# Attention's small matmuls get a fixed operand, and part of the one-hot strips goes through a DRAM table

**Trace summary.** The page is one execution under the profiler, slowest core; times in us unless marked ns, Lnnn a source line. Parts: engine busy times, 40 slices in busy tenths (PEclk is TensorE's granted clock), DMA queues, the critical chain, the costliest instruction groups (busy, mean ns, idle before and its releaser), DMA issues. The chain is left out here.

```text
span 6261.8 us, 149363 instructions
## 1 busy us (share of the span) xinstructions
PE 4717.4 (75%) x58935; PEld 3294.4 (53%) x58935; DVE 3616.6 (58%) x3920; ACT 2090.1 (33%) x5585; POOL 3076.3 (49%) x2864
## 2 busy tenths in 40 slices
PE   1555776777496958999848899867987889666764
PEld 1444665666353434444427888864544444356664
DVE  5877998888502046666667766771002000289997
ACT  0222225777200018988846655650000000000000
POOL 0000005888464717777615555544371636057775
PEclk9666998889798969999977777877998899789998
DMA  5886665777597929888824544436895989356664
GB/s 150 259 252 215 235 234 221 288 288 287 205 363 255 362 83 351 331 318 328 316 97 187 187 167 151 184 125 240 317 358 200 328 311 354 123 178 230 233 233 144
DMA packets 526191, 1516.56 MB, mean 242 GB/s; under 512 B 70918, under 2 KB 382280, under 8 KB 459208
## 3 DMA queue, kind: packets, MB, share of 16 engines
q1 hardware_dynamic: 433226, 1355.76, 59.8%
q0 software_dynamic: 65856, 102.87, 5.0%
q10 hardware_dynamic: 26656, 51.39, 2.2%
HBM read 1084.81 MB, written 425.00 MB: 241 GB/s over the span
## 5 line engine op out<-in xcount | busy, mean ns | idle before, releaser
L211 POOL DMA_INDIRECT gate_b<-mv_rows,mv_idx x1568 | 1780.8, 1136 | 517.0 <-issue 480.9
L1406 PE MATMUL ps_h<-ring,h 128*128 128x512 bf16 (+1 forms) x4116 | 865.4, 364 | 191.1 <-DMA ring<-adjT_s 151.1
L1406 PEld LDWEIGHTS ps_h<-ring,h 128*128 128x128 bf16 x4116 | 388.7, 100 | 635.7 <-issue 274.5
L3018 POOL TENSOR_TENSOR g_msg<-g_msg 128x455 f32<-128x455 f32 x343 | 470.4, 1378 | 395.1 <-DVE g_msg L2869 395.0
L2988 ACT ACTIVATE g_msg<-g_psg,g_expw 128x64 f32<-128x64 f32 x2401 | 532.1, 361 | 338.5 <-PE g_psg L2941 322.8
L1456 DVE COPY high<-ps_h 128x512 f32<-128x512 f32 x42 | 29.1, 692 | 1001.9 <-PE ps_l L1411 1001.9
L3277 POOL TENSOR_TENSOR q_msg<-q_msg 128x448 f32<-128x448 f32 x343 | 488.2, 1433 | 156.3 <-DVE q_msg L3188 156.3
L1445 ACT COPY low<-ps_l 128x448 f32<-128x448 f32 x42 | 22.4, 532 | 1613.9 <-PE ps_l L1411 1613.9
L841 POOL IOTA f_spare_i<- 128x8 int32 x1 | 0.1, 134 | 915.5 <-POOLq L106 915.5
L1411 PE MATMUL ps_l<-ring,h 128*64 128x448 bf16 x4116 | 445.4, 356 | 0.0
L196 POOL DMA_DIRECT2D mv_rows<-gate_d x196 | 111.4, 568 | 569.6 <-issue 485.7
(11 more groups left out here) (383 smaller groups left out, 10066.1 us busy)
## 6 DMA issues: line engine op xcount, KB each, us to landing
ring<-adjT_s SPq DMA_DIRECT2D x196, 1568.0 KB, 11.2
ring<-adj_s SPq DMA_DIRECT2D x98, 1568.0 KB, 11.1
adj_s<-m_strip SPq DMA_DIRECT2D x49, 1568.0 KB
adjT_s<-m_strip SPq DMA_DIRECT2D x49, 1568.0 KB
g_rows<-src_hot SPq DMA_DIRECT2D x49, 1568.0 KB, 10.6
g_rowd<-dloc_d SPq DMA_DIRECT2D x49, 1568.0 KB, 6.9
q_rows<-src_hot SPq DMA_DIRECT2D x49, 1568.0 KB, 6.6
q_gates<-gate_b SPq DMA_DIRECT2D x343, 224.0 KB, 3.2
```

The costliest lines, as they stand in the source:

```text
L211: nc.gpsimd.indirect_dma_start(gate_b, bass.IndirectOffsetOnAxis(ap=mv_idx[:, b, k:k + 1], axis=0), mv_rows[:, b, k * D:(k + 1) * D], None ...
L1406: nc.tensor.matmul(sums(ps_h[:, bank, h], h), h3[:, k, 0:P], moving(t, h), start=k == 0, stop=k == NT - 1)
L3018: nc.gpsimd.tensor_tensor(msg[:, b, 2, :], msg[:, b, 1, :], upper(b, 1), ALU.subtract).then_inc(last, 1)
```

**Starting point.**

| what | value |
|---|---|
| median time of three runs | 6240.73 us (6235.69 to 6282.45) |
| profiled execution: its time, its span | 6263.53 us, 6261.8 us |
| attention, 200 us of it (3600 to 3800): TensorE, VectorE, ScalarE, GpSimd busy | 186.31, 131.81, 114.45, 105.73 us |
| the same 200 us: matmuls of `spread_of` (49 a block) | 490 |
| last network, 200 us of it (5700 to 5900): units of GpSimd (7 a block), copies of finished blocks | 101, 14 |
| adjacency, 157 us of it (1252 to 1409): TensorE, VectorE, ScalarE, GpSimd busy | 119.62, 139.01, 113.84, 136.45 us |
| HBM over the span | 241 GB/s |

**Reference program.**

```python
# attention: nodes h, edges src -> dst
edges = h[src] @ We + We_b
logits = mish(edges @ Ws + Ws_b + h[dst] @ Wr + Wr_b) @ Wa
unnorm = exp(logits - segment_max(logits, dst)[dst])
weights = unnorm / segment_sum(unnorm, dst)[dst]
x = x + segment_sum(weights * edges, dst)
# last network
x_t, e_t = mlp(layernorm_relu(x)), mlp(edge_attr)
out = h + segment_sum(x_t[src] * e_t, dst)
x = x + layernorm(out)
```

**Patch.** In `build_blocks` VectorE copies three of the 14 units in place of four. In attention the table of largest logits is laid out by target block, ScalarE copies the part of a block into a fixed buffer `g_near` ahead of it, and the 49 matmuls of `ends_of` read that buffer; two pieces of VectorE's work move by one or two units; and once a block the last ten of the 25 groups of the target strip are stored in a new DRAM table `dst_hot`. The last network loads these ten groups, and VectorE makes only the first fifteen.

```diff
@@ -140,6 +140,8 @@
     dloc_d = dram("dloc_d", (NT, NT, P), BF16)
     lrow_d = dram("lrow_d", (NT, NT, P), F32)
     src_hot = dram("src_hot", (NT, P, NT * P), BF16)
+    KEPT = 15
+    dst_hot = dram("dst_hot", (NT, P, (NT2 // GP - KEPT) * P * GP), BF16)
     xt_d = dram("xt_d", (NP, D), F32)
     lin_d = dram("lin_d", (EP,), F32)
     wgt_d = dram("wgt_d", (EP,), F32)
@@ -856,7 +858,7 @@
 
         UNIT = 7
         UNITS = 2 * NT // UNIT
-        ON_DVE = (7, 9, 11, 13)
+        ON_DVE = (8, 10, 12)
         with ExitStack() as c:
             def sb(name, shape, dt=BF16):
                 return c.enter_context(nc.sbuf_tensor(name, shape, dt))
@@ -2716,7 +2718,8 @@
                         nc.scalar.copy(h3[:, :, part * D:(part + 1) * D], t_sb[:]).then_inc(e_cut, 1)
                     for k, (lo, hi) in enumerate(strips):
                         act.wait_ge(turned, len(strips) + k + 1)
-                        nc.scalar.copy(top_v[:, lo * NT:hi * NT], ps[:, k, 0:(hi - lo) * NT]).then_inc(raised, 1)
+                        by_block = top_v[:].rearrange("p (d s) -> p s d", s=NT)[:, lo:hi, :]
+                        nc.scalar.copy(by_block, ps[:, k, 0:(hi - lo) * NT].rearrange("p (s d) -> p s d", d=NT)).then_inc(raised, 1)
                     act.wait_ge(e_cut, 4)
                     nc.scalar.copy(h3[:, :, 2 * D:3 * D], t_sb[:]).then_inc(e_cut, 1)
 
@@ -2741,6 +2744,7 @@
             msg = sb("g_msg", [P, RG, 3, U * C1])
             outs = sb("g_outs", [P, 2, 3, C1])
             expw = sb("g_expw", [P, 2, NT])
+            near = sb("g_near", [P, NT, 4], BF16)
             shift = sb("g_shift", [P, NT])
             best = sb("g_best", [P, NT])
             lack = sb("g_lack", [P, NT])
@@ -2754,11 +2758,12 @@
             tops = ps_m[:, 0, 0:4 * NT].rearrange("p (n a) -> p n a", a=4)
             wide = ps_m[:, 1, 0:3 * NT].rearrange("p (n a) -> p n a", a=3)
             at_end = logits[:].rearrange("p (d s) -> p d s", s=NT)
-            pl, iv, picks_d, hots, ends, chain, maxed, spread, shifted, exped, gath, scaled, rest, last, scat, outed, summed, fin = (
-                sem(f"g_{n}") for n in ("pool", "iota_s", "picks_d", "hots", "ends", "chain", "maxed", "spread", "shifted",
+            pl, iv, nears, picks_d, hots, ends, chain, maxed, spread, shifted, exped, gath, scaled, rest, last, scat, outed, summed, fin = (
+                sem(f"g_{n}") for n in ("pool", "iota_s", "nears", "picks_d", "hots", "ends", "chain", "maxed", "spread", "shifted",
                                         "exped", "gathered", "scaled", "rest", "last", "scattered", "outed", "summed", "fin"))
             rows_in = [sem(f"g_rows{b}") for b in range(2)]
             rowd_in = sem("g_rowd_in")
+            hot_out = [sem(f"g_hot_out{b}") for b in range(3)]
 
             def upper(b, part):
                 return msg[:, b, part, :].bitcast(BF16).rearrange("p (f k) -> p f k", k=2)[:, :, 1]
@@ -2805,15 +2810,25 @@
                                 sp.wait_ge(gath, chunk(i, J))
                                 sp.nop(nofuse=True)
                             row_s(i, J + 1)
+                            hot_kept(i, J + 1)
                             if not (isinstance(i, int) and number(i, J) == NT - 2):
                                 sp.wait_ge(spread, number(i, J, 2))
                                 sp.nop(nofuse=True)
                                 dst_row(i, J + 2)
+                    def hot_kept(i, J):
+                        sp.wait_ge(hots, number(i, J, 1) * 2)
+                        sp.nop(nofuse=True)
+                        line = dst_hot[bass.ds(number(i, J), 1)].rearrange("a p f -> p (a f)")
+                        sp.dma_start(line, hot[J % 3][:, KEPT:NT2 // GP].rearrange("p g v k -> p (g v k)")) \
+                            .then_inc(hot_out[J % 3], 16)
                     row_s(0, 0)
                     dst_row(0, 0)
                     sp.wait_ge(spread, 1)
                     dst_row(0, 1)
+                    hot_kept(0, 0)
                     all_blocks(sp, step)
+                    for b in range(3):
+                        sp.wait_ge(hot_out[b], 16 * ((NT + 2 - b) // 3))
 
                 @block.vector
                 def _(dve):
@@ -2829,6 +2844,7 @@
 
                         if not (isinstance(i, int) and number(i, J) < 3):
                             dve.wait_ge(scat, chunk(i, J - 2))
+                            dve.wait_ge(hot_out[J % 3], i * 64 + 16 * (J // 3))
                         col = ids[:, bass.ds(number(i, J), 1), 0, :].rearrange("p a (g k) -> p (a g) k", k=GP)[:, pairs]
                         shape = [P, pairs.stop - pairs.start, P, GP]
                         nc.vector.tensor_tensor(hot[J % 3][:, pairs], iota_v[:].unsqueeze(1).to_broadcast(shape),
@@ -2876,14 +2892,14 @@
                             elif J > 0:
                                 remainder(i, J - 1, U - 1)
                             if more:
-                                if u == 1:
-                                    pick_d(i, J + 1)
                                 if u == 2:
                                     peaks_of(i, J + 1)
+                                if u == 3:
+                                    pick_d(i, J + 1)
                                 if u == 5:
                                     shift_of(i, J + 1)
                             if after:
-                                if u == 3:
+                                if u == 4:
                                     hots_of(i, J + 2, slice(0, 12))
                                 if u == 6:
                                     hots_of(i, J + 2, slice(12, NT2 // GP))
@@ -2910,10 +2926,9 @@
                         pe.wait_ge(hots, number(i, J, 1) * 2)
                         if not (isinstance(i, int) and number(i, J) == 0):
                             pe.wait_ge(maxed, number(i, J))
-                        own = peak[:].rearrange("p (s d) a -> p d s a", d=NT)
+                        pe.wait_ge(nears, number(i, J, 1))
                         for n in range(NT):
-                            rows = own[:, bass.ds(number(i, J), 1), n, :].rearrange("p d a -> p (d a)")
-                            mm = nc.tensor.matmul(tops[:, n, :], hot[J % 3][:, n // GP, :, n % GP], rows, start=True, stop=True,
+                            mm = nc.tensor.matmul(tops[:, n, :], hot[J % 3][:, n // GP, :, n % GP], near[:, n, :], start=True, stop=True,
                                                   skip_group_check=True)
                         mm.then_inc(ends, 1)
 
@@ -2976,6 +2991,13 @@
                         act.wait_ge(shifted, number(i, J, 1))
                         nc.scalar.activation(expw[:, J % 2, :], shift[:], ACT.Exp).then_inc(exped, 1)
 
+                    def nearest(i, J):
+                        if not (isinstance(i, int) and number(i, J) == 0):
+                            act.wait_ge(ends, number(i, J))
+                            act.nop(nofuse=True)
+                        mine = peak[:].rearrange("p (d s) a -> p d (s a)", s=NT)[:, bass.ds(number(i, J), 1), :]
+                        nc.scalar.copy(near[:].rearrange("p s a -> p (s a)"), mine.rearrange("p d f -> p (d f)")).then_inc(nears, 1)
+
                     def scale(i, J, u):
                         b = (J * U + u) % RG
                         if u == 0:
@@ -2998,11 +3020,14 @@
 
                     def step(i, J, more):
                         for u in range(U):
+                            if u == 0 and more:
+                                nearest(i, J + 1)
                             scale(i, J, u)
                             if u == 4 and J > 0:
                                 put(i, J - 1)
                             if u == 6 and more:
                                 expo(i, J + 1)
+                    nearest(0, 0)
                     expo(0, 0)
                     all_blocks(act, step)
                     put(*LAST)
@@ -3113,6 +3138,7 @@
                 sem(f"q_{n}") for n in ("pool", "pieces", "hots", "gathered", "product", "rest", "last", "scattered", "outed",
                                         "summed"))
             rows_in = [sem(f"q_rows{b}") for b in range(2)]
+            hots_in = [sem(f"q_hots_in{b}") for b in range(2)]
             gates_in = [sem(f"q_gate{b}") for b in range(RG)]
             gate_rows = gate_b[0:SLOTS].rearrange("(n p s) d -> n p (s d)", p=P, s=NT)
 
@@ -3140,6 +3166,11 @@
                     def row(i, J):
                         line = src_hot[bass.ds(i * 4 + J, 1)].rearrange("a p s -> p (a s)")
                         sp.dma_start(rows[:, J % 2, :], line).then_inc(rows_in[J % 2], 16)
+
+                    def strip(i, J):
+                        line = dst_hot[bass.ds(i * 4 + J, 1)].rearrange("a p f -> p (a f)")
+                        sp.dma_start(hot[J % 2][:, KEPT:NT2 // GP].rearrange("p g v k -> p (g v k)"), line) \
+                            .then_inc(hots_in[J % 2], 16)
 
```

(16 more changed lines are left out.)

**After the run.** New time over old: 0.9642, so faster.

The changed kernel took 6028.6 us (median of three runs, 6024.86 to 6032.91) against 6240.73 us, a ratio of 0.9642 with a 95% interval of 0.9577 to 0.9706. That is faster, by 212 us and not by the 326 us of the forecast, and outside its range, which ended at 6010 us. The profiled executions are 238.6 us apart (spans of 6261.8 and 6023.2 us), since that of before lies near the upper end of its runs. Three stages explain this difference. Each is measured from the start of its first instruction to the end of its last in the two traces.

A forecast was written before the change was run, and what follows sets the result against it. TensorE was taken to bound attention, with VectorE next, and VectorE the last network. The terms summed to 6241 - 260 - 65 - 10 = 5906 us; likeliest 5915 us with some waits kept, range 5850 to 6010 us.

The forecast's parts named there:

- TensorE sets attention's period, and the register address makes 49 matmuls slow: Attention: TensorE, busy 186 of 200 us, sets the period; 49 register-addressed matmuls fall from 6.43 us to about 1.4.
- 5.3 us saved in each of 49 blocks: Attention: the fixed buffer shortens each block's period by 5.3 us in 49 blocks, 260 us in all.
- The end, 14.3 us: Attention: expected period near 14.3 us after the change, with VectorE's 13.2 us of work as the limit.
- The start, 19.6 us: Attention: period before the change of about 19.6 to 20 us a block, set by TensorE.
- TensorE would need some 12 us a block: Attention: after the change TensorE needs some 12 us a block, and VectorE with 13.2 us becomes the limit.
- The clock would rise with fewer slow matmuls: Attention: mean granted clock, 0.77 before, rises with fewer slow matmuls and gives another microsecond or two.
- The copy on ScalarE and the strip's store hide: Attention: the small copy on ScalarE and the store of the strip hide.
- The last network, 65 us: Last network: ten groups fewer on VectorE, 1.46 us a block, the load taking back little; 1.3 us in 49 blocks.
- The adjacency, 10 us: Adjacency: the unit moved from VectorE to ScalarE gives perhaps 10 us.
- The slower rival: Attention gains nothing; last network's load adds 2.8 us a block against 1.46 saved: about 6306 us. Slower by over 1%: 0.02.

**Why the prediction was right in its direction and wrong in its size.**

**The main cause of the measured time.** Of the 239 us between the two traces (212 us by the medians), 145 come from attention, whose blocks run in 773 us in place of 918. Two parts of the change make this. With the fixed buffer alone attention takes 855 us (63 less, and the whole kernel 58 us less): the 49 small matmuls take 1.4 us in place of 6.43 in each of 24 looped blocks. With VectorE's two pieces moved as well it takes 773 us (another 82): the comparison of the row of targets no longer stands at the head of VectorE's queue while its DMA is under way (25.5 us of waits in 22 blocks became none), nor does VectorE wait for the matmuls behind it (32.3 us in the same blocks). The rest is the adjacency (44 us in the traces; 36 us by the medians when run alone) and the last network's shorter comparison (49 us).

**TensorE sets attention's period, and the register address makes 49 matmuls slow: right for the looped blocks.** The buffer alone brought their period from 19.6 to 17.3 us. It took 5 us from TensorE in each, so beyond the first 2.3 us another wait was in the way, VectorE's for the row of targets, which the forecast did not count.

**"5.3 us saved in each of 49 blocks": the step that failed.** It was 19.6 minus 14.3 us a block, and both ends were off.

- The end, 14.3 us, was the larger error. The forecast took VectorE's 13.2 us of work from the kernel before as a floor that would stay. It didn't: the changed kernel's blocks take 773/49 = 15.8 us, with VectorE busy for 726/49 = 14.8 us of each. This is 1.5 us x 49 = 73 us of the missing gain. The cause is not that the slow matmuls are gone: with the buffer alone VectorE's work stayed at 654 us, 13.3 us a block. It grew to 726 us when VectorE's pieces were moved. In the new order three remainders follow one another, GpSimd's three subtractions queue up behind them, and VectorE's operations with two inputs from SBUF fall into these and wait. With GpSimd's subtraction cut to 8 columns (one run) the same VectorE instructions took 534 us in place of 726, 10.9 us a block, and attention 687 us in place of 773. So the 13.2 us of the kernel before held some 2 us of such waiting already: its remainders took 887 ns, and 632 with GpSimd's subtractions short. The timeline of the changed kernel shows one such meeting (start, us, engine, line, operation); the remainder, 0.62 us by itself, takes 1.37 us while GpSimd's runs, and ends 0.5 us after it:

```profile
3699.82 2.42 POOL L3043 TENSOR_TENSOR g_msg<-g_msg 128x455 f32<-128x455 f32 x1 [0.70 <-DVE g_msg L2885]
...
3701.36 1.37 DVE L2885 TENSOR_TENSOR g_msg<-g_msg 128x455 f32<-128x455 f32 x1
...
3706.77 0.62 DVE L2885 TENSOR_TENSOR g_msg<-g_msg 128x455 f32<-128x455 f32 x1
```

  GpSimd's own subtraction, in turn, is listed with 2.42 us here and with 0.95 us elsewhere; it began while VectorE's 1.84 us comparison ran. The Trainium skill, in "SBUF — State Buffer", section "SBUF: two separate sides", says that VectorE and GpSimd share a pair of ports as an exclusive lock, that a VectorE operation with two SBUF inputs contends with a GpSimd operation that reads SBUF, and that the later one waits. By that rule a one-element subtraction can wait as long as a large one. The trace agrees (one element went from 160 to 705 ns, 49 elements from 368 to 828, 455 from 887 to 969), and so does the run with GpSimd's subtractions cut short, where one element took 159 ns.

- The start, 19.6 us, holds for 24 blocks only. The other 25 are unrolled, with constant addresses, and ran at 17.1 us (ten in 171 us). The whole stage began at 918/49 = 18.8 us a block, which is 0.84 us x 49 = 41 us of the missing gain. The stretch from 3600 to 3800 us, on which the forecast rested, lies wholly in the loop. The 73 and 41 us make up the 115 us between 260 and 145, but for rounding.

**TensorE would need some 12 us a block: a little low.** It is busy for 640/49 = 13.1 us of each. This cost nothing, since VectorE's 14.8 us came first.

**The clock would rise with fewer slow matmuls: it rose, mostly for another reason.** The mean granted clock over attention went from 0.78 to 0.90; it is a mean over stretches at 2.4 and at 1.2 GHz. The buffer alone brought it to 0.81 in the looped blocks; 0.90 came with VectorE's moved pieces. Why they raise it no run shows.

**The copy on ScalarE and the strip's store hide: right.** Without the store attention took the same 773 us.

**The last network, 65 us: a little too large.** The shorter comparison gives 3.63 - 2.15 = 1.48 us a block, as forecast, but the measured stage is 48.8/49 = 1.0 us a block shorter. Over its 343 instructions the remainder on VectorE went from 857 to 904 ns, which takes back 0.33 us a block; the first product comes 1.6 us later, once. DMA at a share of 0.87 did not bind: VectorE waited 0.6 us for gates in 200 us.

**The adjacency, 10 us: too small.** A copy less on VectorE was worth 0.9 us in each of 49 blocks. In the kernel before VectorE was busy for 266 of 300 us there, and TensorE waited 24 of them for its copies; with a copy less it waited 0.6 us. The forecast gave no working for this term.

**The slower rival** (the weights and not the address make the matmuls slow, for 6306 us) did not come: the small matmuls' weights stayed as they were, and the time of 49 fell from 6.43 to about 1.4 us.

**What to carry to other kernels.**

A window in the middle of a loop does not stand for unrolled blocks: count the blocks of each kind first, by a line that only one kind has. The engine next in line is not a floor at its measured busy time when it shares something with another engine. Where VectorE and GpSimd both read SBUF, look at how long the smallest two-input operation takes when the other engine is idle and when it is busy, and ask after every move in one engine's order which operations now meet; here the order decided it, and not how dense the schedule was. An early instruction that waits for a DMA is worth moving behind work that is ready: on top of the buffer this brought more than the buffer itself, although it made VectorE's work longer.

**What the runs showed of the hardware.**

- A matmul whose moving operand is addressed by a register cost far more than one with a constant address: 49 of them took 6.43 us against 1.38 us, with a register operation of 46 ns listed for each on TensorE's queue. ScalarE's copy of 196 values a block, which does the addressing once, took 0.34 us.
- A VectorE subtraction of one element with two SBUF inputs took 159 ns where it met none of GpSimd's subtractions, and 705 ns on average in the changed kernel, where nearly all of them did. GpSimd's subtraction of 8 columns took from 192 to 1728 ns.
- The gather behind the slow small matmuls ran at 1.32 us in place of 0.77. The mean granted clock of the looped blocks was 0.78 with TensorE busy for 95% of the time (447 of 470 us), 0.81 with the buffer alone at 79% (299 of 380 us), and 0.90 with the pieces moved at 84% (319 of 380 us). So the slow matmuls were the smaller part of why it was low.
